# A gated scan with an fp8 projection: W of two blocks split in SBUF and turned by transfers, and a rewritten order of the first steps

## The edit

Block 1 of W still goes through TensorE, scaled by ScalarE. Blocks 2 and 3 are no longer scaled by GpSimd and turned by TensorE: ScalarE writes the scaled high half to SBUF, VectorE the low half, and one transposing transfer for each half of each block writes `w_hi` and `w_lo`; the parts lie in `n_q` until its first use. Row sums write their unused output to `n_bf` instead of `n_q`. W of blocks 2 and 3 is loaded before x tiles 4 to 7. The statistics run 8 tiles ahead of the step instead of 7, the kernel matrix is rounded in steps 3, 4, 6 and 7, its cast comes one step later, and the fp8 casts of x are spread over steps 4 to 12. The first step's order is new on all engines; its products take the high half of W first, then the low one, and the six filler transposes come in two lots of three.

```diff
-    FIRST_STATS = {3: (9, 10)}
-    FIRST_LOW = {3: (8,), 4: (9, 10)}
-    FIRST_ROUND = {4: (0, 1), 5: (2, 3), 6: (4, 5), 7: (6, 7, 8)}
+    FIRST_STATS = {3: (10,), 4: (11, 12)}
+    FIRST_LOW = {3: (8, 9), 4: (10,)}
+    FIRST_ROUND = {3: (), 4: (0, 1), 5: (2, 3), 6: (4,), 7: (5,), 8: (6, 7), 9: (8,), 10: (9, 10), 11: (11,), 12: (12, 13)}
     def stats_at(s):
-        return FIRST_STATS[s] if s in FIRST_STATS else range(s + 7, min(s + 8, TILES))
+        return FIRST_STATS[s] if s in FIRST_STATS else range(s + 8, min(s + 9, TILES))
...
-    Q_STEP = [6, 8] + [LAST_BACK[g - 2] + 1 for g in range(2, G)]
+    Q_STEP = [6, 10] + [LAST_BACK[g - 2] + 1 for g in range(2, G)]
...
-    KERNEL_SCALE = {3: 0, 4: 1, 5: 2, 6: 3}
-    KERNEL_ROUND = {4: 0, 5: 1, 6: 2, 7: 3}
+    KERNEL_SCALE = {3: 1, 5: 2, 6: 3}
+    KERNEL_ROUND = {3: 0, 4: 1, 6: 2, 7: 3}
...
+            def turn_w_part(eb, low, ready):
+                to = (w_hi, w_lo)[low][:, :, :, eb * P:(eb + 1) * P].rearrange("p w k c -> p (w k) c")
+                sp.wait_ge(ready, 2 * (eb - 1))
+                sp.dma_start_transpose(to, flat(w_part(eb, low))).then_inc(w_part_turned[eb - 2], 16)
...
-            load_tile(4)
-            load_tile(5)
             load_w(0, 2, EB)
             load_w(1, 2, EB)
-            load_tile(6)
-            load_tile(7)
+            for t in range(4, 8):
+                load_tile(t)
...
             load_group(2)
+            for eb in (2, 3):
+                turn_w_part(eb, 0, w_part_ready)
+                turn_w_part(eb, 1, w_low_part_ready)
...
+            def scale_and_split_w(w, eb):
+                act.wait_ge(row_inv_ready, eb)
+                nc.scalar.activation(w_part(eb, 0)[:, w], wnat[:, eb, w], ACT.Copy,
+                                     scale=row_inv[:, w, eb:eb + 1]).then_inc(w_part_ready, 1)
...
             gate(0)
-            high_part(4)
-            to_bf(2)
+            scale_and_split_w(0, 2)
+            scale_and_split_w(1, 2)
             sum_rows(0, 3)
             sum_rows(1, 3)
-            split_w(0, 2)
+            high_part(4)
+            to_bf(1)
+            to_bf(2)
+            scale_and_split_w(0, 3)
+            scale_and_split_w(1, 3)
...
+            def scale_and_split_w_lo(w, eb):
+                dve.wait_ge(w_part_ready, 2 * (eb - 2) + w + 1)
+                v.scalar_tensor_tensor(w_part(eb, 1)[:, w], wnat[:, eb, w], row_inv[:, w, eb:eb + 1],
+                                       w_part(eb, 0)[:, w], ALU.mult, ALU.subtract).then_inc(w_low_part_ready, 1)
...
+            scale_and_split_w_lo(0, 2)
             gate(0)
-            measure(6)
+            scale_and_split_w_lo(1, 2)
             scan(0)
...
             def first_half(w, half):
                 tiles = HALVES[half]
                 dst = (pz, ph)[w][:, 0, tiles]
+                pe.wait_ge(w_hi_ready, w + 1)
+                pe.wait_ge(x_hi_ready, tiles.stop)
+                for kb in range(KB):
+                    pe.matmul(dst, w_hi[:, w, kb, 0:P], x_hi[:, 0, tiles, kb], start=(kb == 0), stop=False)
                 pe.wait_ge(w_lo_ready, w + 1)
-                pe.wait_ge(x_hi_ready, tiles.stop)
-                project_hi(dst, w, 0, 0, tiles)
+                for kb in range(KB):
+                    pe.matmul(dst, w_lo[:, w, kb, 0:P], x_hi[:, 0, tiles, kb], start=False, stop=False)
                 pe.wait_ge(x_lo_ready, tiles.stop)
                 return project_lo(dst, w, 0, 0, tiles)
...
             turn_x(0)
+            keep_busy(3)
             turn_w(0, 0)
+            turn_x(1)
             turn_w(1, 0)
...
-            turn_x(1)
-            for _ in range(WARM_UP):
-                pe.transpose(py[:, 1, 0], ident[:], ident[:])
+            keep_busy(3)
+            first_half(0, 0)
             turn_x(2)
-            first_half(0, 0)
-            turn_x(3)
             first_half(1, 0)
             turn_w(0, 1)
+            turn_x(3)
+            turn_w(1, 1)
             first_half(0, 1).then_inc(pz_done, 1)
-            turn_w(1, 1)
             first_half(1, 1).then_inc(ph_done, 1)
...
-                if s < EB:
+                if s == 1:
                     pe.wait_ge(w_lo_ready, 2 * s + 1)
+                elif s < EB:
+                    pe.wait_ge(w_part_turned[s - 2], 2 * 16)
...
-                if s + 1 < EB:
-                    turn_w(0, s + 1)
...
```

More of the change, by code:

```diff
@@ L28 @@
 E4M3_OVER = 7.33e35
-WARM_UP = 6
 SAFE_S_IN_SQUARED = 2.0 ** -6
@@ L80, in gated_scan_kernel @@
     LAST_BACK = [BACK_STEP[g * EB + EB - 1] for g in range(G)]
-    Q_STEP = [6, 8] + [LAST_BACK[g - 2] + 1 for g in range(2, G)]
+    Q_STEP = [6, 10] + [LAST_BACK[g - 2] + 1 for g in range(2, G)]
     STORE_STEP = [LAST_BACK[g] + 2 for g in range(G - 1)]
-    AGAIN_STEP = [7, 10] + [LAST_BACK[g - 2] + 3 for g in range(2, G - 2)] + [50, 54]
-    KERNEL_SCALE = {3: 0, 4: 1, 5: 2, 6: 3}
-    KERNEL_ROUND = {4: 0, 5: 1, 6: 2, 7: 3}
+    AGAIN_STEP = [7, 11] + [LAST_BACK[g - 2] + 3 for g in range(2, G - 2)] + [50, 54]
+    KERNEL_SCALE = {3: 1, 5: 2, 6: 3}
+    KERNEL_ROUND = {3: 0, 4: 1, 6: 2, 7: 3}
     with ExitStack() as ctx:
@@ L187, in gated_scan_kernel @@
         w_scaled_by_act = sem("w_scaled_by_act")
-        w_scaled_by_pool = sem("w_scaled_by_pool")
         w_turned = sem("w_turned")
@@ L191, in gated_scan_kernel @@
         w_lo_ready = sem("w_lo_ready")
+        w_part_ready = sem("w_part_ready")
+        w_low_part_ready = sem("w_low_part_ready")
+        w_part_turned = [sem(f"w_part{i}_turned") for i in range(2)]
         bias_row_ready = sem("bias_row_ready")
@@ L280, in columns, with w_part @@
             return of[:, blocks, eb * BLOCK:(eb + 1) * BLOCK]
+        def w_part(eb, low):
+            return n_q[:, eb - 2, 2 * low:2 * low + 2].bitcast(F16)
         def first_bank(t):
@@ L433, in chain, with scales_of @@
                 ins.then_inc(rstd_chain, 1)
-            def scales_of(t, n=1):
+            def scales_of(t):
                 i, j = t % 4, t % SCALE_SLOTS
-                pool.wait_ge(moments_done, t + n)
-                chain(nc.gpsimd.tensor_scalar(var_eps[:, i:i + n], moments[:, i:i + n, 1], XN_SCALE ** -2,
+                pool.wait_ge(moments_done, t + 1)
+                chain(nc.gpsimd.tensor_scalar(var_eps[:, i:i + 1], moments[:, i, 1:2], XN_SCALE ** -2,
                                               EPS * XN_SCALE ** -2, ALU.mult, ALU.add))
-                chain(nc.gpsimd.tensor_scalar(minus_mean[:, j:j + n], moments[:, i:i + n, 0], -1.0, 0.0,
+                chain(nc.gpsimd.tensor_scalar(minus_mean[:, j:j + 1], moments[:, i, 0:1], -1.0, 0.0,
                                               ALU.mult, ALU.add))
                 pool.wait_ge(rstd_chain, links[0])
-                nc.gpsimd.tensor_tensor(rstd[:, j:j + n], var_eps[:, i:i + n], minus_half[:, 0:n], ALU.pow).then_inc(
-                    rstd_ready, n)
+                nc.gpsimd.tensor_tensor(rstd[:, j:j + 1], var_eps[:, i:i + 1], minus_half[:, 0:1], ALU.pow).then_inc(
+                    rstd_ready, 1)
             def normalise(t):
@@ L456, in normalise @@
                                         ALU.add, ALU.mult).then_inc(xn_ready, 1)
[L458 to L462, removed]
             def cast_kernel(eb):
@@ L488, in tile @@
                 normalise(t)
[L490 to L495, removed]
+            for t in range(5):
+                tile(t)
+            gate(0)
             tile(5)
-            scale_w(2)
-            gate(0)
             tile(6)
-            scale_w(3)
             gate(1)
@@ L504, in _ @@
             tile(8)
+            tile(9)
             for s in range(EB - 1, STEPS):
@@ L508, in _ @@
                     add_x(k)
+                if s - 1 in KERNEL_ROUND:
+                    cast_kernel(KERNEL_ROUND[s - 1])
                 for t in stats_at(s):
                     tile(t)
-                if s in KERNEL_ROUND:
-                    cast_kernel(KERNEL_ROUND[s])
                 if s == LAST:
@@ L535, in sum_rows @@
                 act.wait_ge(w_loaded[w][min(eb, 2)], QUADS * 16)
-                nc.scalar.activation(n_q[:, w, eb], wnat[:, eb, w], ACT.Abs,
+                nc.scalar.activation(n_bf[:, BF_SLOTS - 1 - w], wnat[:, eb, w], ACT.Abs,
                                      accum_out=row_sum[:, w, eb:eb + 1]).then_inc(row_sums_ready, 1)
@@ L555, in first_high_part, with scale_w @@
                                      ACT.Copy).then_inc(x_hi_ready, 1)
-            def scale_w(eb):
+            def scale_w(w, eb):
                 act.wait_ge(row_inv_ready, eb)
-                for w in range(2):
-                    nc.scalar.activation(wnat[:, eb, w], wnat[:, eb, w], ACT.Copy,
-                                         scale=row_inv[:, w, eb:eb + 1]).then_inc(w_scaled_by_act, 1)
+                nc.scalar.activation(wnat[:, eb, w], wnat[:, eb, w], ACT.Copy,
+                                     scale=row_inv[:, w, eb:eb + 1]).then_inc(w_scaled_by_act, 1)
```

(77 more changed lines are left out.)

## What the kernel has to compute

```python
xn = layernorm(x)                                  # x: 4 x 2048 x 512, f32
z = sigmoid(einsum('btd,ed->bte', xn, Wz) + bz)    # Wz, Wh: 512 x 512, f32
h_tilde = einsum('btd,ed->bte', xn, Wh) + bh
log_a, b = log(1 - z + 1e-8), z * h_tilde
h = scan over t of h[t] = exp(log_a[t]) * h[t-1] + b[t]
x_q = e4m3(bf16(xn) / s_in);  k_q = e4m3(kernel / s_k)   # kernel: 512 x 512, bf16
y = bf16((x_q @ k_q) * (s_in * s_k)) + bias
out = x + h + y
```

## Where the time went without the edit

| | |
|---|---|
| time, median of 3 runs | 421.69 us (421.08 to 422.62) |
| the profiled execution | 422.21 us, span 420.4 us |
| TensorE (PE) busy | 399.4 us, 95% |
| VectorE (DVE) busy | 336.4 us, 80% |
| ScalarE (ACT) busy | 333.8 us, 79% |
| GpSimd (POOL) busy | 321.9 us, 77% |
| chain that ended last | PE 77%, POOL 8%, DVE 7%, ACT 2%, issue 2% |

### Its profile

How to read it: one execution, slowest core, us unless ns; L and a number is a source line. 1 busy time by engine, 2 the same in 40 slices (tenths; PEclk the granted TensorE clock), 3 DMA queues, 4 the chain that set the end, 5 groups by cost and what they waited for, 6 DMA issues and landing times.

```text
span 420.4 us, 6528 instructions
## 1 busy us (share of the span) xinstructions
PE 399.4 (95%) x1884; PEld 187.5 (45%) x1884; DVE 336.4 (80%) x510; ACT 333.8 (79%) x544; POOL 321.9 (77%) x402
## 2 busy tenths in 40 slices
PE   2999997999999999999999999999999999999991
PEld 2754443444444444444444444444444444444441
DVE  4696798888888888877787778777877778978985
ACT  3685788799888889888878888888888889979560
POOL 5484678899999998887787778788877786876642
PEclk9999999999999999999999999999999999999998
DMA  8955157598999999999989899999999999999744
GB/s 221 282 173 119 59 100 150 151 187 187 184 247 163 202 245 196 223 191 227 193 200 194 184 199 177 220 193 204 194 203 167 218 180 208 196 190 199 148 101 100
DMA packets 174260, 77.54 MB, mean 184 GB/s; under 512 B 98956, under 2 KB 165004, under 8 KB 174220
## 3 DMA queue, kind: packets, MB, share of 16 engines
q1 hardware_dynamic: 173136, 76.56, 90.1%
q10 hardware_dynamic: 1084, 0.53, 0.5%
HBM read 36.18 MB, written 16.78 MB: 126 GB/s over the span
## 4 chain that ended last, share of the span: by engine, by line
PE 77%; POOL 8%; DVE 7%; ACT 2%; issue 2%; DMA 1%; ACTq 1%; POOLq 0%; DVEq 0%
PE py L976 12%; PE pz L964 11%; PE pz L958 11%; PE pz L959 11%; PE ph L958 11%; PE ph L964 11%; PE ph L959 11%; POOL kq L469 2%; DVE w_natural L800 2%; POOL xn L455 1%; DMA bias_row<-in_L_ffn_bias_dram 1%; POOL rstd L443 1%; POOL a L483 1%; DVE x_again L735 1%; DVE stats L688 1%
## 5 line engine op out<-in xcount | busy, mean ns | idle before, releaser
L958 PE MATMUL ph<-x_hi,w_hi 128*128 128x512 f16 (+1 forms) x264 | 97.8, 373 | 4.3 <-DVE b L786 4.3
L959 PE MATMUL pz<-x_hi,w_lo 128*128 128x512 f16 (+1 forms) x260 | 98.1, 378 | 0.0
L958 PE MATMUL pz<-x_hi,w_hi 128*128 128x512 f16 (+1 forms) x260 | 98.1, 378 | 0.0
L959 PE MATMUL ph<-x_hi,w_lo 128*128 128x512 f16 (+1 forms) x264 | 97.7, 373 | 0.0
L476 POOL TENSOR_TENSOR out_sb<-out_sb,x_again 128x512 f32<-128x512 f32 x56 | 91.4, 1635 | 6.6 <-DMA x_again<-in_L_attn_x_dram 2.5
L744 DVE TENSOR_TENSOR n_lo<-xn,n_hi 128x512 f16<-128x512 f32 x60 | 44.8, 746 | 46.4 <-ACT n_hi L550 46.3
L443 POOL TENSOR_TENSOR rstd<-var_eps,minus_half 128x1 f32<-128x1 f32 (+1 forms) x63 | 76.8, 1220 | 5.3 <-POOL minus_mean L440 0.2
L609 ACT ACTIVATE z<-pz,cols,unscale 128x512 f32<-128x512 f32 x64 | 49.3, 770 | 32.0 <-PE pz L964 32.0
L483 POOL TENSOR_SCALAR a<-one_minus_z 128x512 f32<-128x512 f32 x64 | 39.8, 621 | 39.5 <-ACT one_minus_z L614 37.4
L964 PE MATMUL pz<-x_lo,w_hi 128*128 128x512 f16 (+1 forms) x260 | 66.3, 378 | 0.0
L964 PE MATMUL ph<-x_lo,w_hi 128*128 128x512 f16 (+1 forms) x264 | 66.0, 373 | 0.0
(11 more groups left out here) (85 smaller groups left out, 492.3 us busy)
## 6 DMA issues: line engine op xcount, KB each, us to landing
x_ring<-in_L_attn_x_dram SPq DMA_DIRECT2D x14, 1024.0 KB, 6.0
x_again<-in_L_attn_x_dram SPq DMA_DIRECT2D x56, 256.0 KB, 4.8
out_dram<-out_sb SPq DMA_DIRECT2D x56, 256.0 KB, 4.6
x_ring<-in_L_attn_x_dram SPq DMA_DIRECT2D x16, 256.0 KB, 6.5
out_dram<-x_ring SPq DMA_DIRECT2D x4, 256.0 KB, 4.1
out_dram<-out_sb SPq DMA_DIRECT2D x6, 128.0 KB, 2.6
w_natural<-in_L_attn_Wz_dram SPq DMA_DIRECT2D x8, 64.0 KB, 3.8
w_natural<-in_L_attn_Wz_dram SPq DMA_DIRECT2D x4, 128.0 KB, 4.4
```

What stands on the lines that cost most here:

```text
L958: pe.matmul(dst, w_hi[:, w, kb, cut], x_hi[:, slot, tiles, kb], start=(kb == 0), stop=False)
L959: pe.matmul(dst, w_lo[:, w, kb, cut], x_hi[:, slot, tiles, kb], start=False, stop=False)
```

## Forecast, written ahead of the run

The prediction took TensorE, busy 399.4 of 420.4 us, to set the end. It summed 421.7 - 1.7 (transposes) - 1.3 (start) - 3.0 (waits on b) + 1.5 (new wait) = 417.2 us, between 414.2 and 420.2.

## On the chip

About level: a run takes 0.47% less time than it did.

| | before | after |
|---|---|---|
| time, median of 6 runs | 421.15 us (420.60 to 422.62) | 419.38 us (418.65 to 419.96) |
| ratio, 95% interval | 1 | 0.9953 (0.9937 to 0.9969) |
| the profiled execution | 422.21 us, span 420.4 us | 418.65 us, span 416.8 us |

The change gains 1.8 us, 0.47%. So the traces tell where time went, and the medians how much. Of the 31 runs of the kernel before that stand beside the first four experiments, 25 took 420.2 to 421.6 us and 6 took 422.4 to 423.2, and the traced one, 422.21 us, lies nearer to the longer ones.

What follows compares the result with a forecast made beforehand.

Steps and rivals of the forecast that it cites:

- two savings: On TensorE: 1.7 us from removed transposes of W and 3.0 us from shorter waits on VectorE's b.
- the new wait: TensorE at step 2: W's transfer lands near 27.7 us, step 1 ends about 26.3; costs 1.5 us.
- The rule of the sum: Whole kernel: TensorE sets the end, so time moves by what moves its queue before near 87 us.
- The 16 transposes: TensorE, W for steps 2 and 3: four groups of 0.43 us removed, saving 1.7 us.
- The start: TensorE's first products: begun on W's high half before the third x tile, fillers earlier; saves 1.3 us.
- The half pace of the first products: TensorE's start: 256 columns took 0.42 us, against 512 in 0.38 later; basis of the 1.3 us saving.
- 3.0 of 4.3 us of waits on b to come back: TensorE, 58 to 87 us: measuring two steps ahead and spreading casts recovers 3.0 us of waits on VectorE.
- The danger named as the strongest: W's four transfers queue, landing in 6 us instead of 3; steps 2, 3 wait; 426 us; slower 0.08.

Runs made afterwards that it cites:

- the first four experiments: Kernel after the change, with x group 3's load behind the turns: 419.36 us; W blocks 2, 3 by TensorE: 419.16; old loop tables: 419.03; old start order: 420.84.

## Looking back

### Why the time came out inside the forecast range, though most of its reasons failed

The time was forecast at 417.2 us, between 414.2 and 420.2, and faster; it is 419.38 us, faster by 1.8 us where 4.5 were summed. The main cause of the measured gain is the new order of the first step: it starts z of step 0, and with it the chain of work on GpSimd and VectorE that holds TensorE later, some 2 us earlier. With that order undone and the rest of the change kept, the kernel took 420.84 us, ratio 0.9987 (0.9966 to 1.0009), no gain; with that order alone (and the new order of loads), W and the loop as before, it took 418.25 us, ratio 0.9920 (0.9899 to 0.9940). That the time fell inside the range is partly luck: two savings, 4.7 us of the sum, brought nothing, and the new wait, 1.5 us of it, cost nothing in the end.

- **The rule of the sum failed.** It said that TensorE sets the end, so that the time moves by what moves TensorE's queue before 87 us, and added up savings on TensorE. But in that stretch other engines hold TensorE. After the change the chain of waits leaves TensorE with z of step 0, at 18.6 us, and comes back at 112.4 us, when the turned halves of group 4 of x land for step 16; before, it lay on ScalarE, GpSimd and VectorE from 17.9 to 86.6 us. Between 42 and 103 us after the change, 50 of its 61 us lie on GpSimd, which waited for 2.9 us there, and VectorE for 2.5. TensorE that arrives earlier waits longer: with one load moved, step 4 started 1.0 us earlier and step 17 where it did (116.80 against 116.68 us). With the old order of the start, z of step 0 began at 20.70 us instead of 18.59, and the chain stood 2.1 us later through to 100 us. With GpSimd's pass over the gate left out of the first 16 steps, the waits on b (1.4 us), the VectorE instruction that empties TensorE's buffer for h_tilde, and those on group 4's turned halves (1.0 us) both vanished, and the time fell to 416.90 us, ratio 0.9887 (0.9848 to 0.9926). That also made VectorE's scans shorter, so GpSimd's queue and its hold on VectorE are shown together, not apart.
- **The 16 transposes, 1.7 us "removed for certain":** removed they were, but it brought nothing. With W turned by TensorE again and the new orders kept, the kernel took 419.16 us, against 419.38, and step 4 started at 38.33 us, against 38.48. From step 1 to step 4 TensorE took 18.8 us after the change and 17.3 before: waits for transfers, 1.1 us at step 2 and 1.8 at step 4, took more than the transposes had.
- **The start, put at 1.3 us:** the size was near, and the way was another than faster first products alone, as said above. The loss from undoing it was 1.5 us, the gain of it alone 3.2 us (421.42 to 418.25 on that chip). The half pace of the first products, on which the term was built, did not come from the old order alone: in another execution with that order it had gone by 14.56 us. Which piece of the new order does it, the fillers, the earlier measuring or the high half first, was not separated.
- **3.0 of 4.3 us of waits on b to come back:** they fell to 1.4 us, as forecast, but this was not a gain. With the loop's tables as before, the waits on b were 2.5 us, those at step 16 nil, and the time 419.03 us. The waits moved from b to step 16.
- **A new wait of 1.5 us for W:** 1.1 us, a good estimate, and it cost nothing in the end, as the kernel with W turned by TensorE took as long. The danger named as the strongest was that the four transfers of W queue behind the load of x and land in 6 us each; they landed in 3.1 to 3.4 us. It was the other way round: the load of x group 3 stood behind them, and the turns of x group 1 behind that load, one landing after 6.8 us, with a wait of 1.76 us at step 4. With the load moved behind those turns that wait was 0.27 us, and the time stayed at 419.36 us.

The Trainium skill, Perfetto Trace Analysis, section Optimization Strategy, says that kernels can have several regimes in which the most contended engine changes over time, and that the gaps are to be studied within the regime. The trace agrees: over the span TensorE is busy for 95% and GpSimd for 78%, but between 42 and 103 us the chain that ended last lies on GpSimd for 50 of 61 us.

Open is why the new order of the start alone measured lower than the whole change (0.9920 against 0.9953; the intervals just meet at 0.9937 to 0.9940): the traces put step 17 at the same place, 116.64 and 116.68 us.

### What to carry to other kernels

Before adding up savings on the busiest engine, follow the chain of waits back from where that engine begins to run free: if the chain lies on another engine there, ask what starts that engine earlier or shortens its queue; here only that counted. A saving that did not reach the end came back here as a wait somewhere else; compare the start of the first undisturbed step (here step 17, from which every traced kernel took 300 us) and not the waits one by one. And compare medians before explaining a pair of traces: here the traces differ by 3.6 us, the medians by 1.8.

### What the runs showed of the hardware that was not expected

**TensorE's pace at the start.** In the trace of before, the first products, from 14.57 us on, took 0.214 us from start to start for 256 columns, which is 1.2 GHz, and the pace doubled at about 17 us. With the same order of the start and the rest of the change it had doubled by 14.56 us, 0.11 us for 256 columns, and step 1 started at 21.32 instead of 22.72 us. The granted clock reads 1.00 in both stretches, so only the pace shows it. These lines are of the kernel with the old order of the start and the rest of the change:

```profile
14.56 0.27 PE L971 MATMUL pz<-x_hi,w_hi 128*128 128x256 f16 x1
14.67 0.27 PE L972 MATMUL pz<-x_hi,w_lo 128*128 128x256 f16 x1
```

After the whole change the full pace was there at 11.4 us, in the second lot of filler transposes.

**The clock after a wait.** With GpSimd's pass over the gate left out of the first 16 steps, TensorE waited 2.08 us at step 4, the granted clock then fell to 0.50 (1.2 GHz), and the step took 6.88 instead of 5.19 us. The same happened, again to 0.50 and 6.88 us, after a wait of 1.97 us with the old order of the start and the rest of the change; there TensorE waited for other engines again at step 16, 0.8 us, so the end did not follow it. After the change's own wait of 1.76 us at that step, and after one of 1.80 us with the loop's tables as before, the clock stayed at 1.00.

**VectorE's scan beside GpSimd's add.** VectorE was busy for 353.6 us after the change, 336.4 before, with the same 510 instructions. It goes with the loop's tables: with those of before and the rest of the change it was 336.9 us, with the old order of the start and the new tables 355.8. With the new tables and GpSimd's pass over the gate left out of the first 16 steps it was 337.6. VectorE and GpSimd after the change, at one step:

```profile
86.24 1.26 POOL L481 TENSOR_TENSOR out_sb<-out_sb,x_again 128x512 f32<-128x512 f32 x1
86.42 2.17 DVE L813 TENSOR_TENSOR_SCAN h_first<-a,w_natural,b 128x512 f32<-128x512 f32 x1
87.59 0.98 POOL L449 TENSOR_SCALAR var_eps<-moments 128x1 f32<-128x1 f32 x1
```

The scan, which took 1.28 us at most steps before the change, begins during GpSimd's add and takes 2.17; GpSimd's next operation, on one column, takes 0.98 us instead of 0.19 and ends as the scan does. Before, the scan at 86.67 us met another operation of GpSimd, begun after it at 86.82, and took 1.28 us, while that one (`rstd`) took 1.47 us instead of 0.55. The Trainium skill, SBUF — State Buffer, section SBUF: two separate sides, calls the port pair that VectorE and GpSimd share an exclusive lock, for a VectorE instruction with two SBUF inputs beside a GpSimd one that reads SBUF: whichever starts first keeps it for the whole instruction. The rows agree with it, the one that began first kept its time and the other was stretched; that the lock is what stretched them was not tried by itself.
